# Attention of a gated cross-attention block: scores on row groups, context on column groups, normalisation one turn later

## The diff under test

The keys are kept in two copies, one with the even and one with the odd heads set to zero, which ScalarE writes as it applies weight and bias. The scores are products on 32 rows (two heads) each. The context product gives the transposed context directly, with a weight of 32 columns per head (16 for each side), and a product with ones gives the sums in the same places; VectorE takes the reciprocal of a whole bank and multiplies. The sides are added by the output projection, whose weights stand twice in `wo_sb`. The roots are one power on GpSimd, and `norm_qk` and `take_context` come one turn later.

```diff
+        k2 = area[:, 0:2 * G * P].rearrange("p (g a c) -> p g a c", g=G, a=2)
+        place = [(r, g, a) for r in range(RG) for g in range(G) for a in range(2)]   # RG = 4
+        head_at = [g * HG + 2 * r + a for r, g, a in place]
+        rsum = area[:, o:o + 2 * D]
...
# GpSimd
-            def diagonals(t):        # 2 products 128 x 1024 with head_mask
+            def copy_v(t):
+                pool.wait_ge(s("v_ready"), 2 * (t + 1))
+                reuse(pool, "pv_ps", t)
+                pool.tensor_copy(v_now[...], v_all[:, bass.ds(t, 1), ...]).then_inc(s("v_now_ready"), 1)
+            def root_qk(t):
+                pool.wait_ge(s("qk_var_ready"), t + 1)
+                reuse(pool, "qkn_ready", t)
+                pool.tensor_tensor(root[:, :], qk_var[:, :], minus_half[:, :], ALU.pow).then_inc(s("root_ready"), 1)
             def attention(t):
+                copy_v(t); root_qk(t + 2); rstd_x1(t - 1)
# ScalarE
+                for a in range(2):
+                    act.activation(k2[:, :, a, 0:MAIN], tk[:, :, 0:MAIN], ACT.Identity, scale=wb_k[:, a, 0:1], bias=wb_k[:, a, 1:2])
+                    act.activation(k2[:, :, a, MAIN:P], tk[:, :, MAIN:P], ACT.Identity, scale=wb_k[:, a, 2:3], bias=wb_k[:, a, 3:4])
             def attention(t):
+                exps(t, 0); take_qk(t + 1); take_prob(t, 0); exps(t, 1); squares(t + 2)
+                take_xn1(t - 2); take_prob(t, 1); take_v(t + 2)
+                if at(t, B - 1): silu_up(0, 0); silu_up(0, 1)
+                if at(t, B): take_hp(0)
+                norm_x1(t - 1)
# VectorE
             def var_qk(t):           # the shift, the constant and the nine Newton operations go
+                dve.tensor_scalar(qk_var[:, :], qk_ss[:, :], 1.0 / HD, EPS_QK, ALU.mult, ALU.add).then_inc(s("qk_var_ready"), 1)
             def take_context(t):
+                dve.wait_ge(s("pv_ps"), t + 1)
+                link(dve.reciprocal(rsum, bank[0]))
+                reuse(dve, "attn_ps", t)
+                dve.tensor_tensor(ctx_t[:, :, :].rearrange("p r c -> p (r c)"), bank[2], rsum, ALU.mult).then_inc(s("ctx_t_ready"), 1)
             def attention(t):
+                softmax_shift(t, 0); norm_qk(t + 1); take_context(t - 1); softmax_shift(t, 1)
+                bias_qk(t + 2); residual(t - 1); var_qk(t + 2); stats_x1(t - 1, 0..2)
# TensorE
+            def scores(t):
+                pe.wait_ge(s("q_t_ready"), t + 1)
+                pe.wait_ge(s("k2_ready"), 4 * (t + 1))
+                reuse(pe, "prob_t_ready", G * t)
+                for g in range(G):
+                    for r in range(RG):
+                        rows = slice(32 * r, 32 * (r + 1))
+                        last = mm(bank[4 + r][:, g * 2 * P:(g + 1) * 2 * P], q_t[rows, g, :], k2[rows, g, :, :].rearrange("p a c -> p (a c)"), ...)
+            def context(t):
+                pe.wait_ge(s("v_now_ready"), t + 1)
+                pe.wait_ge(s("prob_t_ready"), G * (t + 1))
+                for n in range(H):
+                    i, j = divmod(n, 2 * G)
+                    mm(bank[2][32 * j:32 * (j + 1), i * P:(i + 1) * P], v_now[:, head_at[n], :], prob_t[:, n, :], ...)
+                for j in range(2 * G):
+                    last = mm(bank[0][32 * j:32 * (j + 1), :], side_ones[...], prob_t[...][:, j, :, :], ...)
             def project(t):          # 4 products in place of 2; turn_ctx and take_ctx go
+                for r in range(RG):
+                    last = mm(bank[0][:, 0:D], ctx_t[:, r, :], wo_sb[:, r, :], start=r == 0, stop=r == RG - 1)
             def attention(t):
+                queries_keys(t + 2); turn_qk(t + 1); turn_prob(t, 0); project(t - 1); turn_xn1(t - 2)
+                values(t + 2); turn_prob(t, 1); scores(t + 1); context(t)
+                if at(t, B - 1): layer_up(0)
+                if at(t, B): layer_down(0); similarities(0)
# VectorE, after the last turn (it was ahead of the turn B)
+            top_keys(0)
```

More of the change, by code:

```diff
@@ L78, in gated_xattn_peer_kernel @@
         iota_row = sb("iota_row", [P, P], bf16)
-        minus_half = sb("minus_half", [P, B])
+        minus_half = sb("minus_half", [P, 2 * H])
         bqk = sb("bqk", [P, 2 * D])
@@ L83, in gated_xattn_peer_kernel @@
         wb = sb("wb", [P, 6])
+        parity = sb("parity", [P, 2])
+        wb_k = sb("wb_k", [P, 2, 4])
         bo_t = sb("bo_t", [P, D])
@@ L108, in mask_area @@
             return area[:, i * PAIRS * P // 2:(i + 1) * PAIRS * P // 2].bitcast(bf16).rearrange("p (a b) -> p a b", a=a)
-        k_diag = heads_area(0, H).rearrange("p (g h) c -> p g h c", g=G)
+        RG = P // 32
+        k2 = area[:, 0:2 * G * P].rearrange("p (g a c) -> p g a c", g=G, a=2)
+        place = [(r, g, a) for r in range(RG) for g in range(G) for a in range(2)]
+        head_at = [g * HG + 2 * r + a for r, g, a in place]
         shifted = heads_area(1, H)
@@ L114, in gated_xattn_peer_kernel @@
         prob_t = heads_area(3, H)
-        SUM = HD
         o = 4 * H * P
-        v_ext = area[:, o:o + B * H * 2 * (HD + 1)].rearrange("p (b h s d) -> p b h s d", b=B, h=H, s=2)
-        o += B * H * 2 * (HD + 1)
-        ctx_part = area[:, o:o + 2 * D].rearrange("p (h s d) -> p h s d", h=H, s=2)
+        v_all = area[:, o:o + B * D * 2].rearrange("p (b h s d) -> p b h s d", b=B, h=H, s=2)
+        o += B * D * 2
+        rsum = area[:, o:o + 2 * D]
         wq_sb = area2[:, 0:512].rearrange("p (g n) -> p g n", g=G)
         wkv_sb = area2[:, 512:1536].rearrange("p (a n) -> p a n", a=2)
-        wo_sb = area2[:, 1536:2048].rearrange("p (g n) -> p g n", g=G)
+        v_now = area2[:, 1536:2048].rearrange("p (h c) -> p h c", c=2 * HD)
+        side_ones = sb("side_ones", [P, 2, HD])
+        wo_sb = sb("wo_sb", [P, RG, D])
         qk = area2[:, 2048:2560].rearrange("p (h d) -> p h d", d=HD)
@@ L126, in gated_xattn_peer_kernel @@
         q_t = area2[:, 3584:3840].rearrange("p (g c) -> p g c", g=G)
-        k_t = area2[:, 3840:4096].rearrange("p (g c) -> p g c", g=G)
         wret_sb = area4[:, 0:1024].rearrange("p (c n) -> p c n", n=P)
@@ L134, in gated_xattn_peer_kernel @@
         x_tile = area5[:, 0:D].rearrange("p (g c) -> p g c", g=G)
-        ctx_sb = area5[:, D:2 * D]
-        ctx_t = area5[:, 2 * D:3 * D].rearrange("p (g c) -> p g c", g=G)
+        ctx_t = area5[:, 2 * D:4 * D].rearrange("p (r c) -> p r c", r=RG)
         xn1 = sb("xn1", [P, D])
@@ L141, in gated_xattn_peer_kernel @@
         qk_var = sb("qk_var", [P, 2 * H])
-        qk_bits = sb("qk_bits", [P, 2 * H], i32)
         root = sb("root", [P, 2 * H])
-        root_sq = sb("root_sq", [P, 2 * H])
-        root_err = sb("root_err", [P, 2 * H])
         smax = sb("smax", [P, 2, H])
-        rsum = sb("rsum", [P, H, 2])
         stat1 = sb("stat1", [P, 6])
@@ L263, in gated_xattn_peer_kernel @@
         z_bank = (5, 6, 3, 4)
-        up_bank = lambda t: (1, 2) if at(t, 0) else (3, 4)
-        down_bank = lambda t: 0 if at(t, 0) else 2
+        up_bank = lambda t: (5, 6) if at(t, 0) else (3, 4)
+        down_bank = lambda t: 1 if at(t, 0) else 2
         sim_bank = lambda t: (7, 4) if at(t, 0) else (0, 1)
@@ L299, in _ @@
             load_tile(1)
-            sp.dma_start(wo_sb[:, :, :], w_o.rearrange("(g p) n -> p g n", p=P)).then_inc(s("wo_in"), 16)
+            for j in range(2 * G):
+                for side in range(2):
+                    sp.dma_start(wo_sb[(2 * j + side) * HD:(2 * j + side + 1) * HD, :, :],
+                                 w_o.rearrange("(g r a d) n -> g a d r n", g=G, r=RG, a=2)[j // 2, j % 2]).then_inc(s("wo_in"), 16)
             load_tile(2)
@@ L352, in _ @@
                                     base=0, pattern=[[-HD, HG]], channel_multiplier=1))
-            link(pool.affine_select(out=head_mask[:, :], in_=head_mask[:, :], compare_op=ALU.is_ge, fill=0.0,
-                                    base=HD - 1, pattern=[[HD, HG]], channel_multiplier=-1))
+            pool.affine_select(out=head_mask[:, :], in_=head_mask[:, :], compare_op=ALU.is_ge, fill=0.0,
+                               base=HD - 1, pattern=[[HD, HG]], channel_multiplier=-1).then_inc(s("head_mask_ready"), 1)
             link(pool.memset(side_mask[:, :], 1.0))
@@ L379, in _ @@
                       allow_small_or_imprecise_dtypes=True).then_inc(s("iota_ready"), 1)
-            def diagonals(t):
[L383 to L387, removed]
+            def copy_v(t):
+                pool.wait_ge(s("v_ready"), 2 * (t + 1))
+                reuse(pool, "pv_ps", t)
+                pool.tensor_copy(v_now[:, :, :].rearrange("p (b h) c -> p b h c", b=1),
+                                 v_all[:, bass.ds(t, 1), :, :, :].rearrange("p b h s d -> p b h (s d)")).then_inc(s("v_now_ready"), 1)
+            def root_qk(t):
+                pool.wait_ge(s("qk_var_ready"), t + 1)
+                reuse(pool, "qkn_ready", t)
+                pool.tensor_tensor(root[:, :], qk_var[:, :], minus_half[:, :], ALU.pow).then_inc(s("root_ready"), 1)
             def rstd_x1(t):
```

(148 more changed lines are left out.)

## The program it belongs to

```python
q = _ln((layernorm(x) @ Wq + bq).reshape(b, s1, H, HD), qn_w, qn_b)      # per head, 16 columns
k, v = main rows (112):  _ln(y_main @ Wk + bk), y_main @ Wv + bv
k_dca, v_dca = last 16 rows: the same with Wkv_dca
ctx = softmax(q k^T * SCALE) v + softmax(q k_dca^T * SCALE) v_dca
x = x + tanh(g_xattn) * (ctx @ Wo + bo)
x = x + tanh(g_ffn) * experts(layernorm(x))
```

## Where the time went without the edit

| what | value |
|---|---|
| median of 3 runs | 440.18 us (438.44 to 446.07) |
| the profiled execution | 441.93 us, span 440.2 us |
| TensorE busy | 374.6 us (85%) |
| VectorE busy | 351.5 us (80%) |
| ScalarE busy | 212.8 us (48%) |
| GpSimd busy | 51.4 us (12%) |
| L961 scores, 64 instructions | 37.9 us, 727 ns each |
| L978 context, 256 instructions | 29.5 us, 276 ns each |
| L386 mask product on GpSimd, 16 | 30.0 us, 1895 ns each |
| L442 exponential, 16 | 16.9 us, 1057 ns each |

### One profiled run, no edit

The page is one execution under the profiler, slowest core; times in us unless marked ns, Lnnn a source line. Parts: engine busy times, 40 slices in busy tenths (PEclk is TensorE's granted clock), DMA queues, the critical chain, the costliest instruction groups (busy, mean ns, idle before and its releaser), DMA issues.

```text
span 440.2 us, 12418 instructions
## 1 busy us (share of the span) xinstructions
PE 374.6 (85%) x4765; PEld 314.2 (71%) x4780; DVE 351.5 (80%) x1179; ACT 212.8 (48%) x452; POOL 51.4 (12%) x57
## 2 busy tenths in 40 slices
PE   0839898989988997846799999899999999993996
PEld 0625666757766685826789799798898898882985
DVE  3798789779778335688987988989989989988770
ACT  1203452463463471462674764764764746744510
POOL 2453321430430400000000000000000000000000
PEclk9976989998998898886899999999999999998889
DMA  7205306000000000040500500500403205005000
GB/s 230 73 23 163 113 1 209 19 13 5 18 0 1 0 1 1 2 191 4 194 3 2 205 4 1 204 0 21 183 0 115 89 0 199 5 0 205 5 13 13
DMA packets 14659, 27.88 MB, mean 63 GB/s; under 512 B 4770, under 2 KB 12964, under 8 KB 13476
## 3 DMA queue, kind: packets, MB, share of 16 engines
q1 hardware_dynamic: 14628, 27.46, 17.9%
HBM read 26.28 MB, written 1.18 MB: 62 GB/s over the span
## 4 chain that ended last, share of the span: by engine, by line
DVE 39%; PE 35%; issue 14%; ACT 6%; DMA 3%; POOL 1%; DVEq 1%; SPq 1%; ACTq 0%; POOLq 0%
PE wide L1152 9%; PE wide L1133 6%; DVE wt_hi L877 6%; PE wide L961 4%; PE bank L978 3%; DVE qk_bits L674 3%; DVE pick L786 2%; DVE area L842 2%; DVE z_k L853 2%; DVE area L852 2%; DVE side_i L812 2%; PE bank L1133 2%; PE bank L1080 2%; PE bank L1161 2%; PE bank L926 2%
## 5 line engine op out<-in xcount | busy, mean ns | idle before, releaser
L1161 PE MATMUL bank<-up_sb,area 128*128 128x256 f32 x256 | 57.2, 382 | 0.7 <-ACT area L562 0.7
L1161 PEld LDWEIGHTS bank<-up_sb,area 128*128 128x128 f32 x256 | 48.0, 190 | 7.0 <-ACT area L562 0.8
L1152 PEld LDWEIGHTS wide<-wt_hi,area 128*128 128x128 bf16 x1536 | 40.5, 97 | 13.0 <-DVE wt_hi L877 8.0
L1152 PE MATMUL wide<-wt_hi,area 128*128 128x32 bf16 x1536 | 41.4, 178 | 8.4 <-DVE wt_hi L877 8.4
L523 ACT ACTIVATE area<-wide 128x512 bf16<-128x512 f32 x72 | 41.1, 600 | 9.0 <-PE wide L1101 6.9
L842 DVE TENSOR_TENSOR area<-lo_hi_k,iota_row 128x2048 bf16<-128x2048 bf16 x32 | 38.8, 1220 | 1.3 <-issue 1.3
L386 POOL TENSOR_TENSOR area<-area,head_mask 128x1024 f32<-128x1024 f32 x16 | 30.0, 1895 | 78.4 <-ACT area L434 78.4
L961 PE MATMUL wide<-area 128*128 128x512 f32 x64 | 37.9, 727 | 0.8 <-POOL area L386 0.5
L442 ACT ACTIVATE area<-area 128x1024 f32<-128x1024 f32 x16 | 16.9, 1057 | 43.2 <-DVE area L697 43.2
L1133 PE MATMUL wide<-area 128*128 128x32 bf16 x1152 | 31.7, 177 | 5.7 <-DVE area L827 5.5
L1133 PEld LDWEIGHTS wide<-area 128*128 128x128 bf16 x1152 | 30.3, 96 | 6.1 <-DVE area L827 5.8
(11 more groups left out here) (159 smaller groups left out, 736.7 us busy)
## 6 DMA issues: line engine op xcount, KB each, us to landing
area<-lo_scratch SPq DMA_DIRECT2D x8, 2048.0 KB, 7.3
up_sb<-up SPq DMA_DIRECT2D x1, 2048.0 KB, 9.2
x<-x SPq DMA_DIRECT2D x1, 1024.0 KB, 7.0
area<-x_t SPq DMA_DIRECT2D x8, 128.0 KB, 2.0
wup_sb<-w_up_t SPq DMA_DIRECT2D x1, 1024.0 KB, 5.1
down_sb<-down_t SPq DMA_DIRECT2D x1, 1024.0 KB, 5.0
out<-y_out SPq DMA_DIRECT2D x8, 128.0 KB, 6.8
area<-w_kv SPq DMA_DIRECT2D x1, 512.0 KB, 3.9
```

The source lines that it names most:

```text
L1152: last = mm(bank[scatter_bank[q]][:, j * 2 * EC:(j + 1) * 2 * EC], pick_k[:, pair, :], wt_hi[:, part, pair, :], start=part == 0, stop=part ...
L1161: last = mm(bank[2][:, 0:D], wt_e[:, c, :], up_sb[:, c, :], start=c == 0, stop=c == EC - 1)
```

## Expected

A once-per-tile loop, with TensorE and VectorE both close to full, was taken as the bound. Seven turns of about 15.3 us becoming 14.3 in the middle case, less a tail of 1 to 4, was put at 10 us less: 430 us, 414 to 448.

## Timing with the edit

New time over old: 1.011, so slower.

The changed kernel takes 444.6 us (median of 20 runs, 443.09 to 447.64); the kernel before takes 440.09 us beside it. The ratio is 1.011, with a 95% interval of 1.0092 to 1.0127: slower, by about one per cent. The prediction was 430 us, between 414 and 448. Some executions of a kernel run one or two per cent slower than its others; the ratios here compare the others alone.

A forecast was written before the change was run, and what follows sets the result against it.

The forecast's parts named there:

- The circle of the turn: Tile loop: the next tile's scores wait for both probability halves; 11.8 us without the context, 13.2 to 15.8 with it.
- the other terms: Turn without reciprocal: scores 1.3, two shifts 2.7 each, normalising 0.7, product 0.7, exponential 1.1, transposes 1.1, copy 1.0, handovers 1.2.
- The scores: On TensorE, eight products on 32 rows, four row groups side by side: 1.0 to 1.5 us in place of 4.6.
- The term of the reciprocal: In the context on VectorE, a reciprocal of 512 columns where there were 16: 0.7 us to about 3.3 us.
- the eleven operations on VectorE: Small operations per tile that go, about 0.2 us each, the first held to 1.60 by GpSimd: some 3.5 us.
- the tail: After the last tile, the first expert layers stand behind the last context, giving back 1 to 4 us.
- The strongest way to slower: Reciprocal over 7 ns a column, row groups overlapping little: turn 17.5 us, time about 455; slower by over 2% had 0.15.

## Review

### Why the prediction was wrong

The change was forecast as 10 us faster and came out 4.5 us slower. The main cause is the reciprocal of the softmax sums. The old attention took it of 16 columns twice per tile; the rebuilt one takes it of a whole bank of 512 columns, and that is 3.35 us on VectorE, inside both circles that close the middle turns: the one from scores to scores, and the one from the variances' root to the next root. With an operation of 0.69 us in its place the changed kernel took 429.84 us in place of 444.6, and ran 2.3% faster than the kernel before. The second cause is the power on GpSimd that replaced the small operations on VectorE: 5.44 us, for which the forecast had nothing.

**The circle of the turn was found, with one member missing.** The prediction said that all scores of a tile wait for both probability halves of the tile before, and that this path, with both softmax shifts, the context, the exponential, transposes and a copy, sets the turn: 12.5 us and the reciprocal. With the power replaced by a cheap product, the turn at a granted clock of 1.00 was 14.6 us, that is 11.2 and the reciprocal; so the other terms were 1.3 us too high together. What was missing is the output projection. It has twice the products of before (1.99 us in place of 1.03) and stands in TensorE's order between the context and the transposes of the second half; the chain of that turn goes over it, and the second shift ends 0.14 us earlier. No run moved the projection, so what another place would give is open. The scores were forecast at 1.0 to 1.5 us and take 1.15. The Trainium skill, "TensorE: Matmul & The Clock Gate", section "Measured speedup vs the span model", gives 3.07 times for four row groups of 32 rows. This trace agrees roughly: halves of 1.98 and 1.88 us before against 1.15 for the whole are 3.4 times.

**The term of the reciprocal was sized wrongly.** The prediction read 16 columns at 0.221 us against 0.189 us for a plain operation on 32, saw that either the column or the start must be dear, put 512 columns at 0.7 to 3.3 us and went on with a turn of 14.3, in which the reciprocal has 1.8. It is the column: 3.35 us, a little over the top of the span, and 1.5 us a turn over the middle, 11 us in seven turns. From 16 to 512 columns that is 6.3 ns a column; a product of 512 columns, at 0.69 us against 0.154 for a one-column operation, costs 1.0. The other rows of the trace before would not have settled it: against that one-column operation, 8 columns at 0.203 us come to 6 ns a column and 16 at 0.221 to 4, and between these two it is 2, which gives 1.3 to 3.3 us for 512. The Trainium skill, "VectorE: DVE Perf Modes", section "First, the fixed hardware budget", says that VectorE's reciprocal is a step-by-step division with a repeat count of 8. No run here shows the steps; the trace agrees in that a column costs six times that of a product.

**The power was left out of the sum.** The prediction removed the eleven operations on VectorE and put nothing on GpSimd in their place. The power of 32 columns takes 5.44 us. The trace before had it at two sizes, 0.556 us for one column and 1.494 for seven, that is 0.156 us a column and 5.4 us for 32. It closes a circle of its own (power, normalisation, reciprocal, product, second shift, bias, squares and their sum), and one turn at a granted clock of 1.00 was that circle's 15.54 us, against the 14.6 of the circle of the scores; another took 14.59, after one of 17.23 at 0.90 that had let the power finish ahead of its use. Alone it cost 6.6 us: a cheap product in its place gave 437.96 us, of which 5.6 us are that tile 0 starts earlier. Putting the old steps on VectorE back alone gave 441.41 us, so the power is about 3 us worse than what it replaced. The two costs together are worth 24.2 us: with neither, the kernel took 420.4 us, and its best turns of 11.9 us were TensorE's own work but for one copy of ScalarE.

**The sum does not give 10 us.** By the prediction's own terms, seven turns of 14.3 in place of 15.3 us are 7 us less, and the tail takes 1 to 4 of them back: 3 to 6 us less, and not 10. With the measured reciprocal the same terms give a turn of 15.9, 4 us more in seven turns and 5 to 8 with the tail, near the 4.5 measured. That this comes out is partly luck: the rest of the circle was 1.3 us shorter than summed, and the power, which was not in the sum, brought the turn back to 15.5.

**The mean of the turns was the right thing to compare.** The prediction set its new turn against 15.3 us, the mean of seven turns before; the five middle ones took 16.09 in the mean, the first and the last 13.67 and 12.70. The middle turns became 0.56 us shorter, and the first and the last 1.9 and 2.7 longer, so the seven became 1.8 us longer. In the last turn it is the reciprocal: with that replaced it took 12.83. The first stayed at 14.3 to 14.9 us with the reciprocal, the power or both replaced, and took 12.35 with the old roots on VectorE; what lengthened it is not settled.

**The tail** was put at 1 to 4 us later; it was 1.2. The strongest way to slower, a reciprocal of over 7 ns a column and row groups that hardly overlap, was half of what happened: the column is 6.3 ns, and the groups overlap.

### What to carry to other kernels

When a change trades many small operations for one on a wide tile, get the price per column of that very operation before multiplying; here a column cost 6 ns in a reciprocal on VectorE and 156 in a power on GpSimd, where one of a product on VectorE cost 1. Two sizes give it only where they lie far apart: one and seven columns foretold the power, but 8 and 16 gave 2 ns a column for the reciprocal that costs 6. Where the trace has only small sizes, a run of the operation at the wanted size settles more than the middle of a wide range. Follow each operation that is "moved off" an engine until its result is used: it is off the busy list there, and may still close the loop. Put into a circle also what an engine does, in its order, between two members of it, as TensorE's output projection here. Compare the first and the last turn of a pipelined loop too, and not only a middle one.

### What the runs showed of the hardware that was not expected

- A power on GpSimd goes by the column: 0.556 us for 1, 1.494 for 7, 5.44 for 32, where a product of the same 32 takes 0.25.
- Before, the shift of the bits of 32 variances took 1.60 us on VectorE in the middle turns, and it ended when GpSimd's mask product did. With the same shift and no mask product seven of eight took 0.16 to 0.18; the first took 5.41 and ended, at 28.34, within 0.03 us of a memset on GpSimd. The Trainium skill, "SBUF — State Buffer", section "SBUF: two separate sides", says that the two engines share a pair of ports which one holds for a whole instruction; this agrees. Of the 3.5 us a tile that the forecast took off VectorE, 1.4 thus went with the mask product and not with the roots.
- TensorE's granted clock took back much of a gain. Without the power, a turn with the clock at 1.00 took 14.6 us and one at 0.90 took 16.3; in the latter the output projection took 3.06 us, at a granted clock of 0.63 in the mean between the two levels of 1.2 and 2.4 GHz, in place of 1.99. TensorE had been idle for 2 us and more ahead of it, behind the reciprocal; it was so in the turn at 1.00 too, so what made the clock fall is open.
- An operation of one column can hold up another engine through the order of a queue: without the reciprocal, ScalarE waited 4.56 us per turn for a 0.55 us power behind the 5.44 us one.
